# The fourth normalization, the gate and the dense experts in one stage

### What is the reference?

```python
h = h + attention(layernorm(h))
x = layernorm(h)
gate_weights = softmax(relu(x @ gw1 + gb1) @ gw2 + gb2)      # 8 experts
top_w, top_idx = top_k(gate_weights, 2)
combine = scatter(softmax(top_w), top_idx)
for e in range(8):
    y = gelu(x @ we1[e] + be1[e]) @ we2[e] + be2[e]          # 128 -> 256 -> 128
    out = out + combine[:, e:e + 1] * y
h = h + out
```

### What does the change do?

Attention's `bn_stats` for the fourth normalization are taken by VectorE as each sequence's output is added, into `stats`. In attention, TensorE's waits for two memsets (`ones_ready` by GpSimd, `v_ones` by VectorE) move from ahead of all its work to ahead of the first scores. The three stages behind attention become one block. Sequences 0 to 2 are normalized by VectorE and ScalarE and gated before the first unit. GpSimd normalizes sequences 3 to 7 and splits them. They are turned, pass the gate's products, and are routed in two groups (3, 4, 5 and 6, 7) at fixed units of the expert loop. The routing arithmetic is the same, on slices of tiles. The bias share of a sequence follows its eighth expert. PSUM for the transposes has one buffer and the gate's products share one bank. The table preloads of Exp and Gelu are gone. The loops over sequences are unrolled.

```diff
@@ attention
             def first_scores(b, p):
+                pe.wait_ge(ones_ready, 2)
+                pe.wait_ge(v_ones, 2)
                 pe.wait_ge(shift_in[p], (b - p) * 8 + 16)
...
-            pe.wait_ge(ones_ready, 2)
-            pe.wait_ge(v_ones, 2)
             schedule(pe, task, step, tasks_first=True)
...
                     V.scalar_tensor_tensor(here, out_bank(b), 1.0 / (V_SCALE * ATT_WO_SCALE), here, ALU.mult, ALU.add).then_inc(out_done, 1)
+                    dve.wait_ge(out_done, b + 1)
+                    for c in range(CHUNKS):
+                        V.bn_stats(stats[:, bass.ds(b * CHUNKS + c, 1), :].rearrange("p a s -> p (a s)"),
+                                   H[:, bass.ds(b * CHUNKS + c, 1), :].rearrange("p a d -> p (a d)"))
@@ gated_experts
+GATE_GROUPS = ((0, 1, 2), (3, 4, 5), (6, 7))
+TURN_UNIT = {3: 3, 7: 4, 11: 5, 26: 6, 30: 7}
+SHIFT_UNIT, PICK_UNIT, SHARE_UNIT = {16: 1, 35: 2}, {18: 1, 37: 2}, {20: 1, 39: 2}
...
+        psT = m.psum("psT", [P, SEQ])
+        psG = m.psum("psG", [P, SEQ])
...
+            def down(u):
+                e, o = expert_of(u), output_of(u)
+                pe.wait_ge(lo_ready, u + 1)
+                if o >= 2:
+                    pe.wait_ge(y_added, o - 1)
...
+            def bias_product(b):
+                o = bias_output(b)
+                if b == 0:
+                    pe.wait_ge(bias_in, 16 * CHUNKS)
+                pe.wait_ge(rows_ready, group_of(b) + 1)
+                pe.wait_ge(y_added, o - 1)
+                T.matmul(psY[:, o % 2, :], rows[:, b, :], bias_blocks[:, :], start=True, stop=True).then_inc(y_psum, 1)
+
+            turn(0)
+            turn(1)
+            gate_hidden(0)
+            turn(2)
+            up(0)
+            gate_logits(0)
+            gate_hidden(1)
+            up(1)
+            gate_logits(1)
+            gate_hidden(2)
+            gate_logits(2)
+            for u in range(UNITS):
+                if u + 2 < UNITS:
+                    up(u + 2)
+                if u == 1:
+                    turn_rows(0)
+                down(u)
+                if expert_of(u) == EXPERTS - 1:
+                    bias_product(batch_of(u))
+                if u - 4 in TURN_UNIT:
+                    gate_logits(TURN_UNIT[u - 4])
+                if u - 2 in TURN_UNIT:
+                    gate_hidden(TURN_UNIT[u - 2])
+                if u in TURN_UNIT:
+                    turn(TURN_UNIT[u])
+                if u - 2 in SHARE_UNIT:
+                    turn_rows(SHARE_UNIT[u - 2])
...
+            for u in range(UNITS):
+                gelu(u)
+                if u < 2:
+                    expert_high(6 + u)
+                if u == 3:
+                    take_rows(0)
+                if u - 4 in TURN_UNIT:
+                    relu(TURN_UNIT[u - 4])
+                if u - 2 in TURN_UNIT:
+                    take_turned(TURN_UNIT[u - 2])
+                if u - 2 in SHIFT_UNIT:
+                    exp_scores(SHIFT_UNIT[u - 2])
+                if u - 2 in PICK_UNIT:
+                    exp_gap(PICK_UNIT[u - 2])
+                if u - 5 in SHARE_UNIT:
+                    take_rows(SHARE_UNIT[u - 5])
...
+        @block.gpsimd
...
+            for b in range(EARLY, SEQS):
...
+                own.link(G.tensor_tensor(mine, H[:, tiles, :], wide(mean[:, tiles]), ALU.subtract))
+                own.link(G.tensor_tensor(mine, mine, wide(var[:, tiles]), ALU.mult))
+                pool.wait_ge(turned, b - 1)
+                own.link(G.tensor_tensor(parts[:, b % 2, HI, :], flat, zero[:, :].broadcast_to([P, CHUNKS * D]), ALU.add))
+                G.tensor_tensor(parts[:, b % 2, LO, :], flat, parts[:, b % 2, HI, :], ALU.subtract).then_inc(pool_lo, 1)
...
+            share(0)
+            low(0)
+            expert_low(6)
+            for u in range(UNITS):
+                if u + 1 < UNITS:
+                    low(u + 1)
+                if u == 0:
+                    expert_low(7)
+                add(u)
+                if expert_of(u) == EXPERTS - 1:
+                    add_bias(batch_of(u))
+                if u - 5 in TURN_UNIT:
+                    score(TURN_UNIT[u - 5])
+                if u in SHIFT_UNIT:
+                    shift(SHIFT_UNIT[u])
+                if u in PICK_UNIT:
+                    pick(PICK_UNIT[u])
+                if u in SHARE_UNIT:
+                    share(SHARE_UNIT[u])
```

More of the change, by code:

```diff
@@ L1505 @@
 W2_SCALE = 2.0 ** 8
-class Gate:
-    def __init__(self, nc, d, routing):
-        self.nc, self.d = nc, d
-        shape = [P, EXPERTS, EXPERT_HIDDEN]
[L1515 to L1586, removed]
@@ L1589, in route_gated, with gated_experts @@
[L1589 to L1595, removed]
+GATE_GROUPS = ((0, 1, 2), (3, 4, 5), (6, 7))
+TURN_UNIT = {3: 3, 7: 4, 11: 5, 26: 6, 30: 7}
+SHIFT_UNIT, PICK_UNIT, SHARE_UNIT = {16: 1, 35: 2}, {18: 1, 37: 2}, {20: 1, 39: 2}
+def gated_experts(nc, H, XT, ident, ident16, d, stats, out):
+    UNITS = SEQS * EXPERTS
+    OUTPUTS = EXPERTS + 1
+    EARLY = len(GATE_GROUPS[0])
+    with ExitStack() as ctx:
+        m = Memory(nc, "ffn", ctx)
+        shape = [P, EXPERTS, EXPERT_HIDDEN]
+        raw1, raw2 = m.sbuf("w1", shape), m.sbuf("w2", shape)
+        w1, w2 = (m.sbuf(name, [P, PARTS, EXPERTS, EXPERT_HIDDEN], F16) for name in ("w1_parts", "w2_parts"))
+        gw1 = m.sbuf("gw1", [P, GATE_HIDDEN])
+        gw1_parts = m.sbuf("gw1_parts", [P, PARTS, GATE_HIDDEN], F16)
+        gb1 = m.sbuf("gb1", [GATE_HIDDEN, 1])
+        gw2 = m.sbuf("gw2", [GATE_HIDDEN, EXPERTS])
+        gb2, rank = m.sbuf("gb2", [P, EXPERTS]), m.sbuf("rank", [P, EXPERTS])
+        b1 = m.sbuf("b1", [P, EXPERTS * BLOCKS])
+        bias_blocks = m.sbuf("bias_blocks", [P, CHUNKS * D])
+        rows = m.sbuf("rows", [P, SEQS, P])
+        statistics = m.sbuf("statistics", [P, 3, TILES])
+        mean, var, tmp = (statistics[:, n, :] for n in range(3))
+        eps, zero = m.sbuf("eps", [P, 1]), m.sbuf("zero", [P, 1])
+        norm = m.sbuf("norm", [P, 2, CHUNKS, D])
+        parts = m.sbuf("norm_parts", [P, 2, PARTS, CHUNKS * D], F16)
+        hidden = m.sbuf("gate_hidden", [GATE_HIDDEN, 2, SEQ])
@@ L1606, in route_gated @@
-        block = ctx.enter_context(nc.Block())
+        m1, m2, gap, r1, work = (per_token[:, n, :] for n in range(5))
+        record = m.sbuf("record", [P, TILES, 32])
+        act_out = m.sbuf("gelu", [P, 2, BLOCKS, SEQ])
+        gp = m.sbuf("gelu_parts", [P, 2, PARTS, BLOCKS, SEQ], F16)
+        psH = m.psum("psH", [P, 2, BLOCKS, SEQ])
+        psY = m.psum("psY", [P, 2, CHUNKS * D])
+        psT = m.psum("psT", [P, SEQ])
+        psG = m.psum("psG", [P, SEQ])
+        turned16 = psT[:, :].bitcast(F16)
@@ new lines, in _, with turn, gate_hidden, gate_logits @@
+            sp.wait_ge(stored, 16 * SEQS)
+        @block.tensor
+        def _(pe):
+            T = nc.tensor
+            def turn(b):
+                if b < EARLY:
+                    pe.wait_ge(norm_lo, b + 1)
+                else:
+                    pe.wait_ge(pool_lo, b - EARLY + 1)
+                if b >= 1:
+                    pe.wait_ge(xt_ready, b)
+                g = group_of(b)
+                if g >= 1 and b == GATE_GROUPS[g][0]:
+                    pe.wait_ge(rows_ready, g)
+                for part in range(PARTS):
+                    for c in range(CHUNKS):
+                        last = T.transpose(turned16[:, (part * CHUNKS + c) * P:(part * CHUNKS + c + 1) * P],
+                                           parts[:, b % 2, part, c * D:(c + 1) * D], ident16[:, :])
+                last.then_inc(turned, 1)
+            def gate_hidden(b):
+                if b == 0:
+                    pe.wait_ge(gate_parts, 1)
+                else:
+                    pe.wait_ge(scored, b)
+                pe.wait_ge(xt_ready, b + 1)
+                split_products(T, psG[0:GATE_HIDDEN, :], lambda part: gw1_parts[:, part, :], lambda part: XT[:, b, part, :],
+                               True, True).then_inc(hidden_psum, 1)
+            def gate_logits(b):
+                pe.wait_ge(hidden_ready, b + 1)
+                for c in range(CHUNKS):
+                    last = T.matmul(psG[:, c * EXPERTS:(c + 1) * EXPERTS], hidden[:, b % 2, c * P:(c + 1) * P], gw2[:, :], start=True, stop=True)
+                last.then_inc(logits_psum, 1)
+            def turn_rows(g):
+                pe.wait_ge(record_ready, g + 1)
+                pe.wait_ge(xt_ready, GATE_GROUPS[g][-1] + 1)
+                for n, b in enumerate(GATE_GROUPS[g]):
+                    last = T.transpose(psT[:, n * P:(n + 1) * P], record[:, b * CHUNKS:(b + 1) * CHUNKS, :].rearrange("p c j -> p (c j)"),
+                                       ident[:, :])
+                last.then_inc(rows_psum, 1)
+            def up(u):
+                b, e = batch_of(u), expert_of(u)
+                if b == 0:
+                    pe.wait_ge(experts_ready, e + 1)
+                if e == 0:
+                    pe.wait_ge(xt_ready, b + 1)
```

(143 more changed lines are left out.)

247 lines of the change are left out of this document (93 added, 154 removed).

### What does the profiler show before the change?

How to read it: one execution, slowest core, us unless ns; L and a number is a source line. 1 busy time by engine, 2 the same in 40 slices (tenths; PEclk the granted TensorE clock), 3 DMA queues, 4 the chain that set the end, 5 groups by cost and what they waited for, 6 DMA issues and landing times. The chain is left out here.

```text
span 1664.8 us, 30376 instructions
## 1 busy us (share of the span) xinstructions
PE 1402.1 (84%) x10956; PEld 778.2 (47%) x10956; DVE 1330.0 (80%) x2231; ACT 1027.0 (62%) x1359; POOL 448.7 (27%) x367
## 2 busy tenths in 40 slices
PE   0477368999999999999996598988988887669998
PEld 0333323444444444444443134555555555437776
DVE  8876779998999999999998567786768652658888
ACT  2110666666656565666664168887978787538886
POOL 7243200000000000000000357686768787200000
PEclk9988589999999999999998689999999998569999
DMA  3001231111110110010100332033213300100000
GB/s 92 16 0 49 70 51 45 24 30 31 26 23 24 26 26 20 26 26 21 25 20 1 78 77 60 20 77 78 52 28 77 77 2 2 52 1 14 13 13 13
DMA packets 64393, 58.41 MB, mean 35 GB/s; under 512 B 10320, under 2 KB 60304, under 8 KB 64272
## 3 DMA queue, kind: packets, MB, share of 16 engines
q1 hardware_dynamic: 63248, 54.64, 13.6%
q0 software_dynamic: 1024, 2.10, 0.5%
HBM read 29.25 MB, written 2.23 MB: 19 GB/s over the span
## 5 line engine op out<-in xcount | busy, mean ns | idle before, releaser
L856 PE MATMUL lstm_ps<-lstm_masked_x,routing_weight_parts 128*128 128x512 f16 x1488 | 361.2, 380 | 25.2 <-DVE lstm_masked_x L995 24.0
L929 ACT ACTIVATE lstm_gates<-lstm_ps,lstm_bias 128x1024 f32<-128x1024 f32 x248 | 272.4, 1107 | 160.9 <-PE lstm_ps L861 151.1
L1421 POOL TENSOR_TENSOR att_prob_parts<-att_prob,att_prob_parts 128x512 f16<-128x512 f32 x256 | 304.6, 1195 | 134.2 <-ACT att_prob_parts L1406 131.9
L861 PE MATMUL lstm_ps<-lstm_hidden_parts,routing_weight_parts 128*128 128x512 f16 x1344 | 326.6, 379 | 0.0
L1405 ACT ACTIVATE att_prob<-att_psS,att_prob_gain 128x512 f32<-128x512 f32 x256 | 183.1, 715 | 82.0 <-PE att_psS L1284 80.5
L856 PEld LDWEIGHTS lstm_ps<-lstm_masked_x,routing_weight_parts 128*128 128x128 f16 x1488 | 143.0, 98 | 193.1 <-DVE lstm_masked_x L995 27.4
L1414 POOL MEMSET att_k_hi_ones<- 1x4096 f16 x2 | 7.0, 3504 | 737.2 <-POOLq L56 737.2
L861 PEld LDWEIGHTS lstm_ps<-lstm_hidden_parts,routing_weight_parts 128*128 128x128 f16 x1344 | 131.5, 98 | 158.6
L1406 ACT ACTIVATE att_prob_parts<-att_psS,att_prob_gain 128x512 f16<-128x512 f32 x256 | 183.2, 716 | 0.0
L1461 DVE TENSOR_REDUCE att_max<-att_psM 128x1 f32<-128x512 f32 x256 | 162.3, 685 | 14.5 <-PE att_psM L1310 12.9
L1351 PEld LDWEIGHTS att_psV<-att_v_ones,att_prob_parts 128*128 128x128 f16 x3072 | 127.3, 100 | 89.1 <-POOL att_prob_parts L1421 40.2
(11 more groups left out here) (281 smaller groups left out, 2220.8 us busy)
## 6 DMA issues: line engine op xcount, KB each, us to landing
lstm_mask<-mask_rows SPq DMA_DIRECT2D x128, 128.0 KB, 3.9
att_q_twice<-att_qk SPq DMA_DIRECT2D x64, 128.0 KB, 2.4
att_k_parts<-att_qk SPq DMA_DIRECT2D x64, 128.0 KB, 2.4
att_q_lo_shift<-att_qk SPq DMA_DIRECT2D x32, 128.0 KB, 2.4
att_k_hi_ones<-att_qk SPq DMA_DIRECT2D x32, 128.0 KB, 2.4
scores_expert_weights<-in_Wi SPq DMA_DIRECT2D x8, 256.0 KB, 4.5
scores_expert_weights<-in_Wh SPq DMA_DIRECT2D x8, 256.0 KB, 4.5
routing_w<-in_we SPq DMA_DIRECT2D x16, 128.0 KB, 2.6
```

Of the source, the lines that this page charges most:

```text
L856: last = T.matmul(ps[:, (n - 1) % BANKS, k, :], wp[:, e, a, g * D:(g + 1) * D], xm[:, u % 2, k, b, :], start=x == 0, stop=first and x == 2)
L861: last = T.matmul(ps[:, (n - 1) % BANKS, k, :], wp[:, e, a, GD + g * D:GD + (g + 1) * D], hp[:, e, k, b, :], start=False, stop=x == 2)
L929: A.activation(gates[:, g, :, :], ps[:, (n - 1) % BANKS, :, :], ACT.Tanh if g == CELL else ACT.Sigmoid, bias=bias[:, at:at + 1], scale=1.0 ...
L1421: nc.gpsimd.tensor_tensor(pp[:, n % 4, LO, :], prob[:, n % 4, :], pp[:, n % 4, HI, :], ALU.subtract).then_inc(p_lo, 1)
```

### How fast was the old version?

| | |
|---|---|
| median of 3 runs | 1668.96 us (1666.99 to 1670.48) |
| profiled execution | 1666.63 us, span 1664.8 us |
| TensorE busy | 1402.1 us (84%) |
| VectorE busy | 1330.0 us (80%) |
| ScalarE busy | 1027.0 us (62%) |
| GpSimd busy | 448.7 us (27%) |
| attention's last addition to H begins, lasts | 1414.54, 0.69 us |
| first statistics of the fourth normalization | 1416.21 us |
| first instruction of the routing on VectorE | 1463.14 us |
| first up product of the dense experts | 1479.13 us |

### What was predicted before the run?

The expert loop was taken as bound by TensorE, busy 100.00 of 100 us. Terms: -6.7 + 2 - 35.5 + 19 + 16 + 2.5 + 0.7 = -2.0 us, so 1667 us; range 1654 to 1680.

### Faster or slower?

New time over old: 0.9911, so faster.

| | before | changed |
|---|---|---|
| median | 1667.97 us (1665.95 to 1670.48, 4 runs) | 1652.31 us (1651.58 to 1654.1, 4 runs) |
| profiled execution | 1666.63 us, span 1664.8 | 1652.83 us, span 1650.3 |

The ratio is 0.9911, with a 95% interval of 0.9893 to 0.9929: faster by 15.7 us.

What follows compares the result with a forecast made beforehand.

Steps and rivals of the forecast that it cites:

- The wait at attention's start: Start of attention: TensorE's first product waits for two GpSimd memsets; moving the wait to the first scores returns 6.7 us.
- The statistics in attention: Inside attention: 32 small VectorE instructions are added, charged at 2 us, 1 of it in the tail.
- The stretch from attention to the first down product: Behind attention: with three sequences turned and gated first, the first down product comes at about 1458.5, 35.5 us gained.
- Work that moves into the loop: TensorE-bound expert loop: bias products 7 us, five sequences' transposes, hidden products and logits 10.5, rows 1.5: 19 us paid again.
- the lower clock at its start: First unit of the expert loop: the lower clock costs 2.5 us.
- the last bias addition: Behind the experts: the last bias addition costs 0.7 us.
- The routing inside the loop: Expert loop, groups two and three: table loads and chained VectorE instructions make TensorE stand 8 us per group, 16 in all.
- The sum: Whole kernel: all gains and costs together give -2.0 us, so 1667 us, practically no change.
- The gain is real but is nearly all given back in the loop: Verdict on the whole change: the loop takes back nearly all the gain, leaving -2.0 us.

### Why was the prediction partly right and missed the time?

Main cause of the outcome, 15.7 us faster: merging the three stages behind attention saves ahead of the expert loop what it costs in the loop, so alone it pays nothing, and the gain hangs on two small moves: TensorE's wait for two memsets, from ahead of all its work in attention to ahead of the first scores, and the 32 statistics of the fourth normalization, from behind attention into it. With both moves undone and only the merged stage left, the stretch ahead of the experts' first down product was 37.8 us shorter and the loop behind it 36.2 us longer, and the kernel took 1667.98 us, ratio to before 1.0007 (0.9995 to 1.0018). With only the two moves, on the old stages, it took 1659.3, ratio 0.9957 (0.9941 to 0.9974), 7.2 us faster. With both it took 1652.31, ratio 0.9911. So about half of the gain needs moves and merge together. One part of that is seen: the statistics, moved, save 4.9 us behind attention when ScalarE loads its table and takes the root first, as in the merged stage, and 2.5 when it waits for the gate's weight before. The rest of it is not assigned, and what each difference of the merged stage (three sequences gated first instead of eight, no barriers) takes off ahead of the loop was not tested apart.

- The wait at attention's start: the prediction had TensorE's wait for two memsets as a serial 6.7 us. TensorE starts 0.04 us after the memset begins instead of 7.01. With the wait alone put back, the stretch from the memset to attention's last addition is 6.2 us longer. The term is right, within a spread of some 4 us between traces with the same attention code.
- The statistics in attention: 2 us were charged, 1 of it at attention's end. 0.87 stand at attention's end. Inside attention the cost is too small to be told: from TensorE's first product to attention's last addition the kernels with the statistics took 486.9 to 492.0 us, the two without them 488.23 and 488.45.
- The stretch from attention to the first down product: the prediction stepped through the new order with durations of the old stage and put that product at 1458.5, 35.5 us sooner. **This is the term that failed, in its size.** It ran at 1444.64, and measured from attention's last addition it came 42.72 us sooner, where the forecast amounts to 34.5 once the statistics at attention's end are counted: 45.0 us forecast, 36.8 measured. Old durations do not hold there in two places. First, TensorE was granted its higher clock, 0.97 between 1422 and 1433 us, and six up products took 1.46 us, where twelve took 5.28 at the start of the old expert stage. In the kernel with the wait put back the granted clock was 0.59 instead of 0.78 over the same 18 us, and the same stretch took 3.5 us longer. Second, the 15 chained instructions of the pick, which ScalarE's first Gelu stands behind, took 4.20 us on 12 tiles instead of 6.52 on 32. Taken together that is an estimate of 5.8 of the 8.2 us, if both were stepped through at their old durations; the prediction gives no parts, and the other 2.4 stay open. VectorE's weight splits are not the reason: a pair took 1.27 us in the old stage beside GpSimd, and the three pairs on the chain in the new one took 2.37 (beside GpSimd), 0.68 and 0.67, about the same in sum.
- Work that moves into the loop: 19 us of products, 2.5 for the lower clock at its start, 0.7 for the last bias addition, 22.2 together. With the routing's exponentials in the loop replaced by copies and its 15 chained instructions by two, the loop took 192.39 us against 170.71 before: 21.7. The sum is right. Of the 2.5 only 1.1 falls into this stretch (a first down product of 2.61 us instead of 1.51), as the slow up products run ahead of it; with 0.7 for the bias addition that leaves about 20 for the products, an estimate by subtraction.
- The routing inside the loop: the prediction had TensorE stand 16 us, by table loads and the 15 chained instructions together. With both cut the loop was 13.3 us shorter: right in mechanism, 2.7 too large. Of the 13.3, 10.7 are TensorE's waits and 2.5 its busy time, of which 1.2 is a down product at the lower clock behind a stop (2.74 us instead of 1.51). Cutting the loads alone shortened the loop by 4.7 us, cutting the chain alone by 5.2, both together by 13.3. The time in which TensorE is not busy nearly adds up (5.9 and 3.8 us less, against 10.8), so each cause has its own stops; most of the 3.4 us that are left over is TensorE's busy time, as with the loads alone cut its products behind both remaining stops ran slower (2.77 and 2.29 us instead of 1.46).
- The sum: the forecast was -2.0 us and the span changed by -14.5. Against the forecast, 8.2 of the 12.5 between them come from the stretch ahead of the loop, 3.3 from the loop, and 1.2 from code that was not changed, where this trace began attention that much sooner, which is chance. The range ended at 1654, 1.7 above the median.

"The gain is real but is nearly all given back in the loop" held for the merged stage alone, to within what can be measured. It was wrong as a verdict on the whole change: the wait's 6 us are not given back, the statistics save 4.9 us behind attention for 0.87 at its end, and the stretch ahead of the loop shrank by more than was counted.

On the table loads: the Trainium skill, "ScalarE: Activation LUTs", "What ACT_TABLE_LOAD costs", gives about 1283 ns for the load and about 1380 ns more for a drain with every switch. The load agrees with the 1.28 us here. The drain does not show: in the loop an activation ends at 1499.44, the load runs from 1499.46 and the exponential begins at 1500.75, so the trace decides for 1.3 us a switch.

### What carries over to other kernels?

When serial work is moved into a loop that one engine bounds, price three things: what that engine must run again, the stops that a dependent chain on a second engine causes (a chain longer than the buffers' slack, here 4.1 us in a unit of 2.63), and the in-order position of the chain ahead of the work that the bounding engine waits for. Look at side edits on the serial path first: a wait moved to its true consumer, and statistics moved into a stage with room, gave 7.2 us on the old stages, while the large merge without them gave nothing. Whether spreading the chain over several units would remove its stops was not tested.

When an order is stepped through, take each duration from a row in which size and neighbours are as they will be: an instruction at its new number of tiles (0.26 us on 12, 0.42 on 32), TensorE at both clock levels as two bounds, VectorE with or without GpSimd beside it.

### What did the runs show of the hardware?

- The same six matmuls of 128x512 took 1.46 us at the higher clock and 2.7 at the lower. In the changed kernel a stop of 3.02 us in the loop was followed by a down product of 2.74 us instead of 1.51, but a stop of 3.48 us some sixty microseconds earlier was not (1.51). With the table loads gone, shorter stops of 2.85 and 2.25 us were followed by up products of 2.77 and 2.29 us. So the fall is not tied to the length of the stop alone.
- VectorE's splits, which read two operands from SBUF, and GpSimd's instructions on SBUF lengthen each other. A weight split of 128x256 took 0.42 us alone and 1.26 beside GpSimd: it began at 1424.74, while GpSimd's instruction ran from 1424.69 to 1425.73. In the loop each delayed the other in turn, in the timeline of the changed kernel:

```profile
1455.57 1.04 POOL L1793 TENSOR_TENSOR ffn_norm_parts<-ffn_norm,ffn_zero 128x512 f16<-128x512 f32 x1 [24.14 <-PE ffn_psT L1598]
...
1456.16 1.53 DVE L1855 SCALAR_TENSOR_TENSOR ffn_gelu_parts<-ffn_gelu,ffn_gelu_parts 128x1024 f16<-128x1024 f32 x1
...
1456.69 2.02 POOL L1794 TENSOR_TENSOR ffn_norm_parts<-ffn_norm,ffn_norm_parts 128x512 f16<-128x512 f32 x1
```

  The split takes 1.23 us otherwise, and GpSimd's subtraction 1.15. The Trainium skill, "SBUF — State Buffer", "SBUF: two separate sides", says that a VectorE instruction with two SBUF inputs and a GpSimd instruction that reads SBUF exclude each other and that the later one waits. Both cases agree: the weight split ended 0.27 us behind GpSimd's instruction; in the loop the split began while GpSimd's first instruction ran until 1456.61, and lasted 0.30 us longer than otherwise, and GpSimd's subtraction began while the split ran until 1457.69, and lasted 0.87 us longer.
